# Gathers of a far group in the hybrid passes of a graph network: with and without waits for steps of TensorE

### Which function is being tuned?

```python
for l in range(5):
    h = leaky(x @ W1[l] + b1[l]) @ W2[l] + b2[l]
    e = leaky(edge_attr @ We1[l] + be1[l]) @ We2[l] + be2[l]
    msg = h[src] * e * dot_scale[l]
    agg = segment_sum(msg, dst, num_segments=n)
    out = x + agg * res_w[l]
    x = (out - mean(out)) * rsqrt(var(out) + 1e-5) * ln_g[l] + ln_b[l]
```

### Which lines change?

The eight gathers of a far group no longer wait for steps of TensorE; what remains is one wait for the indices and one for the buffer (`s_msg`), both ahead of the first gather. The same holds for the first four groups of a pass. The helper `through`, which counted the near steps, goes away.

```diff
-        def through(w, pos, ahead, tail=False):
-
-            m = pos + (TURN * TURNS if tail else 0)
-            return w.c + near_between(m, m + ahead + 1)
-
...
                     pool.wait_ge(s_idx[g], 16)
                     pool.sem_inc(s_turn, 1)
                     for t in range(G):
-                        if g > 0:
-                            pool.wait_ge(s_hid, g + t // 2)
-                            pool.sem_inc(s_turn, 1)
                         gather_row(g, t)
 
-                def group_behind(w, pos, tail=False):
+                def group_behind(w):
                     pool.wait_ge(s_idx[w.u], (w.round + 1) * 16)
                     pool.wait_ge(s_msg, w.g + (U + 1))
                     pool.sem_inc(s_turn, 1)
                     for t in range(G):
-                        if t % 3 == 0:
-                            pool.wait_ge(s_added, w.n + (1 + AHEAD + t // 3))
-                        elif t % 3 == 1:
-                            pool.wait_ge(s_hid, through(w, pos, 5 + t // 3, tail))
-                        else:
-                            pool.wait_ge(s_edge, through(w, pos, 3 + t // 3, tail) + 2)
-                        pool.sem_inc(s_turn, 1)
                         gather_row(w.u, t)
...
-                            group_behind(work(i, pos), pos)
+                            group_behind(work(i, pos))
...
-                        group_behind(w, pos, True)
+                        group_behind(w)
```

### Where does the old version spend its time?

The page is one execution under the profiler, slowest core; times in us unless marked ns, Lnnn a source line. Parts: engine busy times, 40 slices in busy tenths (PEclk is TensorE's granted clock), DMA queues, the critical chain, the costliest instruction groups (busy, mean ns, idle before and its releaser), DMA issues. The chain is left out here.

```text
span 19099.9 us, 414019 instructions
## 1 busy us (share of the span) xinstructions
PE 12782.1 (67%) x130582; PEld 11238.3 (59%) x130582; DVE 9718.6 (51%) x18669; ACT 7035.2 (37%) x13428; POOL 9203.3 (48%) x9383
## 2 busy tenths in 40 slices
PE   0466666546765577776767777776776777677575
PEld 0344444436754476676756666766666666667475
DVE  8444444444568722122255565555556555555523
ACT  0222222201216544343434444444444444444343
POOL 0344444446548554555534444454444455445353
PEclk9777777755556798998988888888888888888798
DMA  2222222212216654554534434443443444344353
GB/s 89 63 74 75 74 74 75 76 40 58 62 49 223 211 150 138 143 142 138 150 93 112 116 94 109 116 116 87 116 115 87 115 117 107 96 115 117 100 149 106
DMA packets 1358517, 2047.09 MB, mean 107 GB/s; under 512 B 548358, under 2 KB 769158, under 8 KB 1357062
## 3 DMA queue, kind: packets, MB, share of 16 engines
q1 hardware_dynamic: 1009441, 1568.71, 27.6%
q0 software_dynamic: 276480, 306.10, 8.6%
q10 hardware_dynamic: 71280, 155.74, 2.1%
HBM read 1600.25 MB, written 429.35 MB: 106 GB/s over the span
## 5 line engine op out<-in xcount | busy, mean ns | idle before, releaser
L1222 POOL DMA_INDIRECT rows_buf<-feature_table,idx_buf x3680 | 3787.3, 1029 | 3650.4 <-issue 1179.3
L897 POOL DMA_INDIRECT rows_buf<-feature_parts,idx_buf x2176 | 2053.8, 944 | 1859.5 <-PE banks L953 838.3
L1342 PE MATMUL banks<-table_parts,tmp 128*128 128x64 bf16 x42630 | 1896.2, 202 | 965.7 <-issue 949.7
L966 PE MATMUL banks<-sums_space,tmp 128*128 128x192 bf16 x13720 | 1935.5, 262 | 870.4 <-ACT sums_space L936 553.4
L751 POOL DMA_INDIRECT rows_buf<-attention_table,idx_buf x1664 | 1594.7, 958 | 1891.8 <-DMA idx_buf<-src_idx 1303.3
L936 ACT ACTIVATE sums_space<-banks 128x384 bf16<-128x384 f32 x3920 | 1574.1, 454 | 2311.7 <-PE banks L953 1808.5
L1342 PEld LDWEIGHTS banks<-table_parts,tmp 128*128 128x128 fp8e4 x42630 | 1672.5, 104 | 1144.6 <-issue 1126.8
L953 PE MATMUL banks<-table_parts,tmp 128*128 128x192 bf16 x13720 | 1925.2, 260 | 309.2 <-DMA tmp<-one_hots 280.2
L966 PEld LDWEIGHTS banks<-sums_space,tmp 128*128 128x128 fp8e4 x13720 | 1392.9, 136 | 1050.4 <-issue 1034.2
L1740 DVE TENSOR_REDUCE red<-banks 128x8 f32<-128x1024 f32 x832 | 1003.4, 1222 | 1728.7 <-remote 1496.7
L1355 PE MATMUL banks<-sums_space,tmp 128*128 128x192 bf16 x14210 | 1552.3, 263 | 458.2 <-DVE sums_space L1447 302.0
(11 more groups left out here) (406 smaller groups left out, 23561.0 us busy)
## 6 DMA issues: line engine op xcount, KB each, us to landing
tmp<-one_hots SPq DMA_DIRECT2D x1995, 448.0 KB
attr_buf<-cell_attr SPq DMA_DIRECT2D x1015, 128.0 KB
one_hots<-tmp SPq DMA_DIRECT2D x245, 448.0 KB
far_features<-tmp ACTq DMA_DIRECT2D x368, 256.0 KB
rows_buf<-feature_table,idx_buf POOLq DMA_INDIRECT x3680
gathered_rows<-rows_buf SPq DMA_DIRECT2D x208, 272.0 KB
rows_buf<-gathered_rows SPq DMA_DIRECT2D x208, 272.0 KB
attr_buf<-far_features SPq DMA_DIRECT2D x184, 256.0 KB
```

The lines of the kernel that those rows point to most:

```text
L897: pool.indirect_dma_start(out=far_rows[:, u, t, :], out_offset=None, in_=table3, in_offset=bass.IndirectOffsetOnAxis(ap=idx_buf[:, u, t:t ...
L966: ins = pe.matmul(bank[4 + h][:, half * 3 * D:(half + 1) * 3 * D], dst_cells[:, k, :, j, half], cell_rows[:, q, j % 2 * 3 * D:(j % 2 + 1) ...
L1222: pool.indirect_dma_start(out=edge_rows[:, u, t, :], out_offset=None, in_=table, in_offset=bass.IndirectOffsetOnAxis(ap=idx_buf[:, u, t:t ...
L1342: ins = pe.matmul(expanded_bank(w)[:, j * D:(j + 1) * D], src_cells[:, w.k, j, side * P:(side + 1) * P], table_parts[:, 2 * (w.k * CELLS + ...
```

### How fast was the old version?

| | |
|---|---|
| median of 3 runs | 19132.07 us (19115.43 to 19134.57) |
| the profiled execution | 19101.58 us, span 19099.9 us, mean granted clock 0.809 |
| PE busy in the whole span | 12782.1 us (67%) |
| hybrid passes in the span | about 9,806 to 17,830 us |
| PE busy from 11,400 to 13,000 us | 1196.22 us of 1,600 |
| DVE, ACT, POOL busy in the same stretch | 925.29, 706.20, 783.85 us |
| granted clock, DMA share, GB/s there | 0.87, 0.41, 109 |

### Faster or slower?

The edit cost 8.2% of the run time.

The kernel after the change took 20,685.66 us (median of 8 runs, 20,666.1 to 20,715.61) against 19,121.02 us before on the same chips: a ratio of 1.0818, 95% interval 1.0806 to 1.0830. The profiled execution has a span of 20,663.2 us where it was 19,099.9 us.

What follows compares the result with a forecast made beforehand. The prediction took TensorE in the hybrid passes as the bound: 1,060 us of new gaps from unbroken gathers, halved to 530 us, nothing given back, on top of 19,121.02 us, gave 19,650 us, between 19,150 and 20,300.

Steps and rivals of the forecast that it cites:

- step from gaps to time: Hybrid passes: of 1,060 us of new TensorE gaps only half, 530 us, was taken as added time.
- What bounds the kernel: Hybrid passes: TensorE sets the pace; its matmuls never wait for gathered rows in steady state, being gathered four groups ahead.
- gathers that arrive earlier: Hybrid passes: nothing given back on the path, since rows already arrive early and the removed waits held only GpSimd.
- The direction, and why: Hybrid passes: slower by over 0.2%, chance 0.70, as unbroken gathers hold back TensorE's instructions once a stock has run down.
- The rival named for a faster kernel: Hybrid passes: gaps go by number of gathers; a fifth of 1,276 us returned, 18,880 us; faster by over 0.2%: chance 0.16.
- three kinds of matmul: Hybrid passes: unexplained idle time of 949.7 us ahead of expansion matmuls, 174.6 and 151.3 us ahead of two others.
- catching up: Hybrid passes: wide matmuls nearly keep pace and a longer clean stretch lets TensorE recover, so 530 us of 1,060 us remain.
- The price of 0.85 us for each gather after the second: Hybrid passes: two gathers of each row free, the other 3.3 a group cost 2.8 us, 0.85 us each.
- the sum before halving: Hybrid passes: one row of eight has six costly gathers, 5.1 us a group, 2.3 us more, 1,060 us in all.
- TensorE's supply of instructions: Hybrid passes: held back while gathers go out back to back; read as the cause of 1,276 us of unexplained gaps.

### Why the prediction missed: right cause, wrong step from gaps to time

The forecast was 19,650 us with 20,300 us as its upper end; the kernel took 20,685.66 us where it had taken 19,121.02 us.

**The main cause, shown.** While GpSimd sends out indirect gathers one behind another, TensorE gets its matmuls only in small batches, and the more gathers stand in the unbroken row the fewer they become. In the 1.25 us that begin 1.5 us after a gather's start TensorE starts 31.6 matmuls and weight loads at the first gather of a row, 12.3 at the third, 6.4 at the seventh, about 3 at the sixteenth. The removed waits had broken the rows up. With pauses of fixed length after the second, fourth and sixth gather of a group, and still no wait for TensorE, the ratio to the kernel before falls from 1.082 to 0.965; with one pause after the fourth it is 1.010. With seven of the eight gathers left out it is 0.934 (one execution), and the idle time ahead of the expansion matmuls (those that pick source rows out of the on-chip table), in which TensorE waited for nothing that the profile shows, is 118 us instead of 1,232.

**What bounds the kernel** was read rightly: TensorE in the hybrid passes. The passes grew from 8,018 to 9,581 us, all of the difference, and nothing came back from gathers that arrive earlier, as was said.

**The direction, and why,** were right: idle time that waits for nothing the profile shows, growing with the length of the row of gathers. The rival named for a faster kernel, that this idle time goes by the number of gathers and not by their order, is refuted by the same eight gathers giving 1.082 in one row, 1.010 with a pause after the fourth and 0.965 with three pauses.

**The step that failed is the one from gaps to time.** The prediction gave each gather after the second in a row a flat 0.85 us, which makes 1,060 us of new gaps, and then took half of it, 530 us, because TensorE would still do wide matmuls at nearly their pace and would catch up in the longer clean stretch. The gaps that it had counted, ahead of three kinds of matmul, grew by 667 us (from 1,276 to 1,943), and the kernel's time by 1,565 us. So a microsecond of added gap cost 2.3 us of time, where the prediction had half of one. The 1,563 us by which the passes grew are these 667, then 295 us of other idle time and 601 us of longer matmuls, for both of which the sum had nothing:

- The wide matmuls don't keep their pace. The gaps ahead of the sums by destination, 192 columns wide, rose from 151.3 to 481.3 us. Fourteen of them take 1.34 us at the full clock; in a row of gathers, at the lower clock, they come in fours with up to 0.94 us of gap:

```profile
14000.66 1.34 PE L1340 MATMUL banks<-sums_space,tmp 128*128 128x192 bf16 x14 [0.89 <-DVE sums_space L1432]
...
14008.16 1.04 PE L1340 MATMUL banks<-sums_space,tmp 128*128 128x192 bf16 x4 [0.94 <-issue]
```

- There is no catching up. In the passes TensorE's idle time went from 2,000 to 2,962 us. Beyond the 667 us, 124 us more were ahead of two other kinds of matmul (73.5 to 197.7 us), and 141 us more in the sums' waits for VectorE (377.2 to 518.6 us), which itself waits for TensorE's results.
- The clock wasn't in the sum. TensorE was granted 0.79 of full speed instead of 0.87 over the passes, and the same matmuls kept it busy for 6,619 us instead of 6,018 us. These 601 us are 38% of the loss. It was busy at the lower level, 1.2 GHz, for about 2,630 us instead of 1,520, and at 2.4 GHz for 3,990 instead of 4,500. In the timeline after the change the clock fell at 14,007 us, in the midst of eight gathers in a row, when matmuls had come in batches of one to seven. It rose at 14,017 us, after 40 matmuls had passed unbroken, and fell again at 14,031 us, in the midst of sixteen gathers. The Trainium skill, "TensorE: Matmul & The Clock Gate" (The HAM clock gate), says that the clock is gated by how busy the engine has lately been. The traces agree in that the clock was 0.79 when TensorE was idle for 31% of the passes and 0.91 when it was idle for 24%, in the run with short pauses. The idle share of the passes alone doesn't fix the clock: with longer pauses, where most of the idle time was waits for VectorE, it was idle for 33% at a clock of 0.83.

The price of 0.85 us for each gather after the second was a little high, and not what made the forecast too low. It came from a mean row of 3.4 gathers. Counted in the trace, 1,778 gathers stood third or later in their row and 1,276 us of gaps make 0.72 us for each; after the change it is 0.68 us for each of 2,841, or 4.2 us a group where the sum before halving had 5.1. Gaps don't vanish without such gathers, though: with a pause after every second gather none stood third, and 448 us were left.

Merging of neighbouring groups into rows of fifteen and sixteen, which the prediction didn't consider either, is small: putting back only the wait ahead of a group's first gather removed those rows and gave 1.075 in place of 1.082. That run also shows that an earlier start of the gathers isn't the cause.

**"TensorE's supply of instructions"** was the prediction's name for what is held back. One form of it accounts for little. The Trainium skill, "Runtime: NRT & Kernel Launch" (Instruction fetch mechanics), says that an engine's instructions are refilled in blocks of 16 KiB through a DMA queue of its own while earlier ones execute. The trace agrees on the size for one of its two instruction queues, which moved 11.52 MB in 703 packets; the other moved 4.93 MB in 602, half that size. Which engines each of them serves the trace doesn't tell. But these blocks aren't what is late, or only in small part. In the passes the large ones took a median of 1.03 us each before and 1.06 us after. Of the gaps over 0.3 us in which TensorE neither multiplied nor loaded weights, those in which a large block landed sum to 305 us before and 307 us after, and those in which a small one landed to 250 and 333 us, while all such gaps rose from 1,796 to 2,663 us. Nor are the DMA engines full: from 14,026.5 to 14,043.4 us, in the worst of the starved stretch, their share was 0.28 and they moved 68 GB/s, below the passes' means of 0.34 and 91 GB/s. And small memsets on GpSimd don't do it, as the pauses were such memsets and the kernel became faster. Whether it is the making of a gather's descriptors or the movement of its small packets that holds TensorE back stays open; both go with every gather, and no run separated them. It is also open whether a break itself helps or the wider mean spacing that it brings.

### What carries over to other kernels?

An indirect gather can cost more on TensorE than on the path that waits for its rows. Where "issue" idle time of TensorE coincides with gathers 1.25 us apart, break them into pairs with short pauses and keep the total below the time that a group may take. Here 1.65 us between gathers, after the second, fourth and sixth of a group, gave 0.965 of the time before: a group took 14.5 us to gather, and the passes had 16.0 us for each. With mostly 2.1 us after every pair a group took 18 us, the rows came late, and the ratio was 1.039. A wait that looks superfluous for correctness may be pacing; and when TensorE loses its supply, add the clock it loses to the sum.

### What was unexpected of the hardware?

- The starvation deepens beyond eight gathers in a row: behind the twelfth 2.6 and behind the sixteenth 3.2 TensorE instructions start in 1.25 us, where it is 31.6 behind the first.
- Here pauses of fixed length beat waits for TensorE's steps: 0.965 against 1. The waits of the kernel before were often met already, and 2,601 of 3,680 gathers followed at once.
- A microsecond of added gap ahead of the three kinds of matmul counted here cost 2.3 us of time, 0.9 us of it by the lower clock.
- Seven of eight gathers cost 14.8% of the kernel's time in close order, though VectorE waited for their rows only 32.2 us in all. With the three short pauses in each group the same gathers cost about 3% (0.965 - 0.934).
